# Narrow mixture stages: full tiles in pairs with 64-row transposes, and six zero fills ahead of the ninth tile's load

## What was changed

A narrow mixture's full tiles run through the pair routine of the split tiles: two up products, two down products of the pair four tiles back, the transposes of the rows of the pair four tiles ahead, and those of the inner values of the pair two tiles back, all in pieces of 64 rows. The single-tile routines go. VectorE makes the lists of destinations at the end of a pair. The load queue issues the fills 0 to 5 ahead of load 8 and the fills 6 to 15 behind the loads 14 to 23.

```diff
--- before.py
+++ after.py
@@ -58,18 +58,12 @@
     return full + [(1, 0, m.E, m.FULL)]
 
 
-def pair_turned(m, a):
-
-    first = a + (m.TURNED if a == m.FULL and m.PLACES == 2 else m.PLACES)
-    return range(first, min(a + 2 + m.PLACES, m.TILES))
-
-
 class Moe:
 
-    def __init__(self, experts, hidden, shared, first=0, turned=2, lag=1, out_lag=2, places=2):
+    def __init__(self, experts, hidden, shared, first=0, lag=2, out_lag=4, places=2):
         self.E, self.H, self.SH = experts, hidden, shared
-        self.TURNED, self.LAG, self.OUT_LAG, self.PLACES = turned, lag, out_lag, places
-        assert out_lag >= 2 * lag and out_lag % 2 == 0 and turned <= places
+        self.LAG, self.OUT_LAG, self.PLACES = lag, out_lag, places
+        assert out_lag == 2 * lag and lag % 2 == 0 and places % 2 == 0
         self.FIRST = first
         assert first * P <= 2 * GW * (NG - 1) - experts * (P - 1)
         self.FULL = -(-((2 * T - 1) // HALF - experts) // 2)
@@ -77,12 +71,12 @@
         self.KH = [min(P, hidden - k) for k in range(0, hidden, P)]
         self.REST = hidden - P
         self.PAIRED = self.REST > 0
-        assert self.REST <= HALF and self.FULL % 2 == 0 and experts % 2 == 0
+        assert self.REST <= HALF and self.FULL % 2 == 0 and experts % 2 == 0 and first % 4 == 0
         self.KS = [min(P, shared - k) for k in range(0, shared, P)]
 
 
-MOE0 = Moe(8, 176, 352, lag=2, out_lag=4)
-MOE1 = Moe(16, 128, 128, first=8, turned=3, lag=2, out_lag=4, places=4)
+MOE0 = Moe(8, 176, 352)
+MOE1 = Moe(16, 128, 128, first=8, places=4)
 MAXE = 16
 Q = 32
 
@@ -615,7 +609,7 @@
                     if j == m.FIRST:
                         sp.wait_ge(*s["rows_out"][1](16 * 2 * GT))
                     if j >= R:
-                        sp.wait_ge(*s["r_xT_psum"](j - R + (2 - j % 2 if m.PAIRED else 1)))
+                        sp.wait_ge(*s["r_xT_psum"](j - R + 2 - j % 2))
                         if j % 4 == 0:
                             sp.wait_ge(*s["dest"]((j - R) // 4 + 1))
                     if j < m.FULL:
@@ -645,9 +639,13 @@
                                      ).then_inc(s["rest_in"][q].sem, 16)
 
                 sp.wait_ge(*s["first_starts" if m.FIRST else "starts"](1))
+                cleared = 6 if m.FIRST else 0
                 for j in range(tiles):
+                    if m.FIRST and j == m.FIRST:
+                        for e in range(cleared):
+                            clear_behind(e)
                     load_rows(j)
-                    if R <= j < R + E:
+                    if R + cleared <= j < R + E:
                         clear_behind(j - R)
                     if m.PAIRED and j == R - 1:
                         for p in range(RESTS):
@@ -863,13 +861,6 @@
 
                 places = m.PLACES
 
-                def xT(j):
-                    act.wait_ge(*s["r_xT_psum"](j + 1))
-                    if j >= places:
-                        act.wait_ge(*s["r_up"](j - places + 1))
-                    act.activation(xsT[j % places], of_tile(0, j, D).rearrange("p (k n) -> p k n", k=KD),
-                                   ACT.Copy).then_inc(s["r_xT"].sem, 1)
-
                 def silu(j):
                     act.wait_ge(*s["r_up"](j + 1))
                     if j >= places:
@@ -885,29 +876,21 @@
 
                 def xT_halves(a):
                     act.wait_ge(*s["r_xT_psum"](a + 2))
-                    act.wait_ge(*s["r_up"](a + 2 - places))
+                    if a >= places:
+                        act.wait_ge(*s["r_up"](a + 2 - places))
                     for r, rows in enumerate(HALVES):
                         act.activation(n_xT[a % places // 2][:, :, rows], turned_half(r), ACT.Copy).then_inc(s["r_xT"].sem, 1)
 
-                def full_tile(j):
-                    silu(j)
-                    xT(j + m.TURNED)
-                    if m.LAG > 1 and j == m.FULL - 1:
-                        xT(j + m.TURNED + 1)
-                    if j >= m.OUT_LAG:
-                        y(j - m.OUT_LAG)
-
-                def split_pair(a):
+                def tile_pair(a):
                     b = a + 1
                     silu(a)
                     silu(b)
-                    y(a - m.OUT_LAG)
-                    if m.LAG > 1 and a + m.PLACES < m.TILES:
-                        xT_halves(a + m.PLACES)
-                    elif m.LAG == 1:
-                        for j in pair_turned(m, a):
-                            xT(j)
-                    y(b - m.OUT_LAG)
+                    if a >= m.OUT_LAG:
+                        y(a - m.OUT_LAG)
+                    if a + places < m.TILES:
+                        xT_halves(a + places)
+                    if a >= m.OUT_LAG:
+                        y(b - m.OUT_LAG)
 
                 def turn_pair(p):
                     act.wait_ge(*s["r_xT_psum"](2 * (p + 1)))
@@ -931,12 +914,10 @@
                     for p in range(m.TILES // 2):
                         pair(p)
                 else:
-                    for j in range(m.TURNED):
-                        xT(j)
-                    for j in range(m.FULL):
-                        full_tile(j)
-                    for a in range(m.FULL, m.TILES, 2):
-                        split_pair(a)
+                    for a in range(0, places, 2):
+                        xT_halves(a)
+                    for a in range(0, m.TILES, 2):
+                        tile_pair(a)
                 for j in range(m.TILES - m.OUT_LAG, m.TILES):
                     y(j)
                 for n in range(held_up(s), NG * nk):
@@ -1310,15 +1291,6 @@
 
                 places = m.PLACES
 
-                def xT(j):
-                    q = j % R
-                    pe.wait_ge(*s["row_in"][q](16 * rows_due(m, j, q)))
-                    if j >= 2:
-                        pe.wait_ge(*s["r_xT"](j - 1))
-                    for k in range(KD):
-                        last = pe.transpose(of_tile(0, j, D)[:, k * P:(k + 1) * P], xs[:, q, k * P:(k + 1) * P], ident[:, :])
-                    last.then_inc(s["r_xT_psum"].sem, 1)
-
                 chosen = [{}, {}]
 
                 def experts(which, first, n, at):
@@ -1339,7 +1311,8 @@
                 def xT_halves(a):
                     for j in (a, a + 1):
                         pe.wait_ge(*s["row_in"][j % R](16 * rows_due(m, j, j % R)))
-                    pe.wait_ge(*s["r_xT"](a))
+                    if a:
+                        pe.wait_ge(*s["r_xT"](a))
                     for i in range(2):
                         for k in range(KD):
                             for r, rows in enumerate(HALVES):
@@ -1349,7 +1322,8 @@
 
                 def hid_halves(a):
                     pe.wait_ge(*s["r_hid"](a + 2))
-                    pe.wait_ge(*s["r_hT"](a))
+                    if a:
+                        pe.wait_ge(*s["r_hT"](a))
                     for i in range(2):
                         for r, rows in enumerate(HALVES):
                             last = pe.transpose(bank[4 + r][:, i * HALF:(i + 1) * HALF], hh[(a + i) % places][rows, 0:P],
@@ -1357,7 +1331,7 @@
                     last.then_inc(s["r_hT_psum"].sem, 2)
 
                 def up(j):
-                    pe.wait_ge(*s["r_xT"](j + 2 - j % 2 if m.LAG > 1 and j >= m.FULL + m.PLACES else j + 1))
+                    pe.wait_ge(*s["r_xT"](j + 2 - j % 2))
                     if j >= 2:
                         pe.wait_ge(*s["r_hid"](j - 1))
                     elif nk == 1:
@@ -1368,17 +1342,8 @@
                                              L["w13"][:, k, e, :], start=(k == 0), stop=(k == KD - 1))
                     last.then_inc(s["r_up"].sem, 1)
 
-                def hid(j):
-                    pe.wait_ge(*s["r_hid"](j + 1))
-                    if j >= 2:
-                        pe.wait_ge(*s["r_hT"](j - 1))
-                    for k, kp in enumerate(m.KH):
-                        last = pe.transpose(of_tile(4, j, 2 * P)[0:kp, k * P:(k + 1) * P],
-                                            hh[j % places][:, k * kp:(k + 1) * kp], ident[:, :])
-                    last.then_inc(s["r_hT_psum"].sem, 1)
-
                 def down(j):
-                    pe.wait_ge(*s["r_hT"](j + 2 - j % 2 if m.LAG > 1 and j >= m.FULL - m.LAG else j + 1))
+                    pe.wait_ge(*s["r_hT"](j + 2 - j % 2))
                     if j >= 2:
                         pe.wait_ge(*s["r_y"](j - 1))
                     elif j == 1 and m.FIRST:
@@ -1389,46 +1354,23 @@
                                              L["w2"][k][:, e, :], start=(k == 0), stop=(k == len(m.KH) - 1))
                     last.then_inc(s["r_down"].sem, 1)
 
-                def full_tile(j):
-                    up(j)
-                    if m.FIRST and j == 1:
+                def tile_pair(a):
+                    up(a)
+                    up(a + 1)
+                    if a == 0:
                         tile_lists()
                     for chunk in list_chunks(m):
```

(92 more changed lines are left out.)

## The program it belongs to

```python
# x: 8 sequences of 256 tokens, 256 features (T = 2048 tokens), float32
x = x + 0.5 * moe0(layernorm(x))        # 8 experts, hidden 176, top 2, shared expert
x = x + hgrn(layernorm(x))              # gated linear recurrence over each sequence
x = x + 0.5 * moe0(layernorm(x))
x = x + 0.5 * moe1(layernorm(x))        # 16 experts, hidden 128, top 2, shared expert
x = x + attention(layernorm(x))
x = x + 0.5 * moe1(layernorm(x))
# moe: scores = sigmoid(x @ gate); the 2 best of scores + bias; their scores normalised
#   routed = sum over e of comb[:, e] * ((silu(x @ W1[e]) * (x @ W3[e])) @ W2[e])
#   return routed + (silu(x @ S1) * (x @ S3)) @ S2
```

## Baseline

| | |
|---|---|
| median of 3 runs | 793.18 us (792.14 to 795.75) |
| the profiled execution's own time | 792.63 us |
| its span | 790.7 us |
| TensorE matmul busy | 706.4 us, 89% |
| TensorE weight load busy | 456.5 us, 58% |
| VectorE busy | 450.8 us, 57% |
| ScalarE busy | 388.1 us, 49% |
| GpSimd busy | 297.3 us, 38% |
| granted TensorE clock, mean | 0.967 of full speed |
| DMA | 101.70 MB, mean 129 GB/s |

### One profiled run, no edit

How to read it: one execution, slowest core, us unless ns; L and a number is a source line. 1 busy time by engine, 2 the same in 40 slices (tenths; PEclk the granted TensorE clock), 3 DMA queues, 4 the chain that set the end, 5 groups by cost and what they waited for, 6 DMA issues and landing times. The chain is left out here.

```text
span 790.7 us, 14462 instructions
## 1 busy us (share of the span) xinstructions
PE 706.4 (89%) x4174; PEld 456.5 (58%) x4174; DVE 450.8 (57%) x1794; ACT 388.1 (49%) x952; POOL 297.3 (38%) x314
## 2 busy tenths in 40 slices
PE   5998999989898999999987899997999988789991
PEld 3446666464455456666453587655677755477651
DVE  4562333349956663333388743357997876553338
ACT  3840444325544813344266355536788867445530
POOL 0473243421312670444317745540011223555450
PEclk9999999999999999999997999999999999899997
DMA  8933444361000234544395465444000011456529
GB/s 287 327 115 126 117 133 135 103 212 34 1 1 15 92 114 115 157 126 127 100 396 216 170 181 175 136 131 143 1 1 1 8 51 51 135 163 188 156 87 319
DMA packets 69964, 101.70 MB, mean 129 GB/s; under 512 B 12640, under 2 KB 58912, under 8 KB 69280
## 3 DMA queue, kind: packets, MB, share of 16 engines
q1 hardware_dynamic: 56448, 63.01, 25.9%
q0 software_dynamic: 13440, 37.77, 13.2%
HBM read 57.41 MB, written 43.33 MB: 127 GB/s over the span
## 5 line engine op out<-in xcount | busy, mean ns | idle before, releaser
L688 POOL DMA_INDIRECT f_result_rows<-arena x152 | 146.6, 965 | 184.7 <-ACT arena L884 165.9
L688 POOL DMA_INDIRECT slot_rows<-XN,slots x128 | 124.8, 975 | 134.3 <-DVE slots L1934 79.6
L1177 PE MATMUL bank<-XT,f_s 128*128 128x512 f32 (+1 forms) x256 | 124.4, 634 | 1.4 <-DMA f_s<-in_f_s 0.8
L1452 PE MATMUL bank<-w,arena 128*128 (+1 forms) x352 | 95.7, 474 | 0.0
L877 ACT ACTIVATE arena<-bank 128x128 f32<-128x128 f32 (+1 forms) x152 | 45.1, 297 | 95.4 <-PE bank L1452 56.0
L884 ACT ACTIVATE arena<-bank 128x256 f32<-128x256 f32 x152 | 54.5, 383 | 61.5 <-PE bank L1481 46.7
L1177 PEld LDWEIGHTS bank<-XT,f_s 128*128 128x128 f32 (+1 forms) x256 | 48.1, 197 | 58.4 <-issue 56.2
L1367 PE MATMUL bank<-w,arena 128*64 (+1 forms) x448 | 80.9, 384 | 0.2
L1452 PEld LDWEIGHTS bank<-w,arena 128*128 128x128 f32 (+1 forms) x352 | 49.4, 172 | 28.1 <-issue 8.3
L2224 DVE TENSOR_TENSOR arena<-arena,bank 128x176 f32<-128x176 f32 (+2 forms) x108 | 26.6, 274 | 65.0 <-ACT arena L877 65.0
L1195 PE MATMUL bank<-f_s,arena 128*128 128x256 f32 (+1 forms) x256 | 59.3, 387 | 2.1 <-DVE arena L2018 1.6
(11 more groups left out here) (227 smaller groups left out, 1306.1 us busy)
## 6 DMA issues: line engine op xcount, KB each, us to landing
arena<-slot_rows SPq DMA_DIRECT2D x104, 136.0 KB
XN<-f_result_rows SPq DMA_DIRECT2D x32, 256.0 KB, 5.4
Y<-f_result_rows SPq DMA_DIRECT2D x32, 256.0 KB, 6.1
arena<-slot_rows SPq DMA_DIRECT2D x96, 68.0 KB
w<-in_f_w SPq DMA_DIRECT2D x1, 4096.0 KB, 16.8
slot_rows<-zeros SPq DMA_DIRECT2D x48, 68.0 KB
w<-in_f_w SPq DMA_DIRECT2D x1, 2816.0 KB, 14.0
f_result_rows<-arena POOLq DMA_INDIRECT x152, 2.8
```

The source lines that it names most:

```text
L688: pool.indirect_dma_start(out=dst, out_offset=bass.IndirectOffsetOnAxis(ap=idx, axis=0), in_=src, in_offset=None).then_inc(done.sem, 16)
L1177: last = pe.matmul(bank[b + n % 2][0:kp, :], w[:, k, c * P:c * P + kp], XT[:, k, g * GW:(g + 1) * GW], start=(k == 0), stop=(k == KD - 1))
L1452: last = pe.matmul(of_tile(2, j, 2 * m.H)[lanes], p_xT[p % 2][:, 2 * i + k, lanes], L["w13"][:, k, e, :], start=(k == 0), stop=(k == KD - 1))
```

## Timing with the edit

The kernel now needs 1.3% more time.

The changed kernel took 803.58 us (median of 4 runs, 797.63 to 803.88) against 792.86 us before (792.14 to 795.75): ratio 1.013, 95% interval 1.0092 to 1.0169, so 10.7 us slower. The profiled execution took 803.58 us, its span is 801.8 us against 790.7 us.

What follows compares the result with a forecast made beforehand. TensorE was taken to bound the two narrow mixtures. Later row loads and split-tile waits made the first 1.7 us slower, the second about 0.5; together 2 us on 793.2, less something for early fills: 794.5 us, between 789.5 and 798.

Steps and rivals of the forecast that it cites:

- The price of a pair: TensorE, full tiles of both narrow mixtures: a new pair costs 3.3 us against 3.26, under 1 us lost over both.
- The ninth tile: Ninth row load waits for the first destinations, at 457.8 instead of 456.4 us; TensorE goes on about 2 us later.
- The first split pair: Wait at the first split tile: late destinations hold back tile 20's load; 1.6 us of waiting, against about 1.9 saved.
- The sum: Per mixture 2.0 us later, 1.9 saved, 1.6 new: 1.7 slower, second mixture about 0.5; together 2 us on 793.2.
- The six early fills: Load queue: they fit into the time in which it waits, cost nothing, and free it, taking something off the sum.
- The other side: Queue early enough for no wait at split tiles, half transposes overlap fully: about 787 us; faster by over 0.5%: 0.2.

## Afterwards

### Why the prediction was wrong

The measured cause first. The change moved VectorE's lists of destinations to the end of a pair of tiles. Every fourth row load waits for such a list, so TensorE waited about 2 us at the ninth tile and 2.0 to 2.7 us at the first split pair of each narrow mixture, and its clock fell to half behind three of these four waits. With the lists made early and all else as changed, the kernel took 787.05 us instead of 803.58 us, and 793.09 us was the time of the kernel before beside it.

The prediction said 794.5 us, 789.5 to 798; the time was 803.58 us. Point by point:

- The price of a pair. It was put at 3.3 us, 0.04 more than two single tiles; the trace shows 3.31 us. The figure held, in part by luck: the two up products took 1.83 us and not 1.72, the down products and transposes 1.48 and not 1.58. With early lists and the fills in their old place, so with little but the pairs left of the change, the kernel took 795.48 us, 1.0026 times the time before (1.0001 to 1.0051).
- The ninth tile. The list was expected at 457.8 us, 1.4 us later than before, and came at 458.47; TensorE was expected to go on about 2 us later, and did so 2.33 us later. Of both delays 0.74 us was there before the tiles, so the change itself brought 1.3 and 1.6 us. The mechanism held, and the size in the first mixture was near. For the second mixture the prediction took a smaller loss, which was wrong: near the start of its tiles TensorE was 5.72 us late (700.06 against 694.34 us), and at the transposes of the ninth tile 7.62 us, so 1.9 us were lost there too.
- The first split pair. The prediction saw that late lists hold back tile 20's load, and estimated 1.6 us of waiting. It was 2.67 and 2.00 us. Right in kind, too small. In the first mixture that load went 0.2 us after its list both before and after the change, and the first split load about 9 us later.
- The sum. It added waits only, and this is the step that failed: it took every product to last as long after a wait as before it. The granted clock fell to 0.50, which is 1.2 GHz, behind three of the four long waits, and the same products took 4.40 to 5.42 us instead of 2.79 us. That is 6.2 us of the 11.1 us by which the span grew, and without it the execution would have been at about 797 us. The 4.9 us that are left, against the 1.3 us forecast, are mostly waits, which were put too low. With TensorE given unread products in the long waits and the rest as changed, the products behind those waits ran at the usual speed and the kernel took 799.42 us; the clock then fell at the start of each mixture, and the interval of this time overlaps with that of the changed kernel, so the worth of the clock rests on the 6.2 us counted in the trace.
- The six early fills. They were said to cost nothing and to free the load queue a little. They cost nothing that shows (with all fills behind the loads and the lists late the kernel took 806.75 us), but were worth more than was said: with early lists 787.05 us against 795.48 us with all fills behind the loads.
- The other side. The prediction gave 787 us as the time if no wait is left and the half transposes overlap fully. The kernel with early lists took 787.05 us, but that is luck: most of the waits went, while the pair gained nothing (3.31 us a pair in the changed kernel), so one of the two reasons didn't hold.

The Trainium skill, TensorE: Matmul & The Clock Gate, section "HAM oscillation — how this bites in real kernels", tells of a kernel in which waits on DMA between groups of products bring the clock down, so that each next group starts slow. By that rule, the trace agrees at three of the four waits: the granted clock was 0.50 for 6.8 us around the end of the wait of 2.67 us, and for 3.4 us each after those of 1.98 and 2.00 us. After the wait of 2.07 us it stayed at 1.00.

The Trainium skill, TensorEngine Tiling (Array Packing), section "Key Properties", says that a change of the tiling mode drains the engine. It fits the pair: 0.14 us less for the transposes (0.52 against twice 0.33 in two single tiles), 0.2 us more for the products beside them (2.79 against 2.60). No run here takes the changes of mode away, so that they are the reason wasn't shown.

One number stays unexplained in part: one of the four runs of the changed kernel took 797.63 us at a mean clock of 0.970, the others 803.58 to 803.88 us at 0.959 to 0.963. Fewer falls of the clock would make that difference, but there is no trace of that run.

### What to carry to other kernels

When single steps are merged into pairs, look at what the small work at the end of a step releases, not only at the engine that bounds: lists of four numbers per partition, the first ready 1.7 us and the fourth 4.9 us later than with early lists, cost 16.5 us here (803.58 against 787.05 us). They belong where their inputs are first ready, before the work of the pair. And a wait of about 2 us on the bounding engine should be priced with its echo: behind 8.7 us of long waits the slow products cost another 6.2 us.

### What the runs showed of the hardware that was not expected

- Around the end of waits of 1.98, 2.00 and 2.67 us with TensorE idle, the granted clock fell to half for 3.4, 3.4 and 6.8 us. Waits of 1.11 and 1.35 us in the kernel before were followed by none.
- The length of a wait alone doesn't decide it: 2.32 us at the start of the second mixture in the kernel before left the clock at 1.00, and 2.02 us at the same place, with the long waits filled, was followed by 3.4 us at half. 2.07 us ahead of tile 8 in the changed kernel left the next products at 1.99 us, and 2.06 us at the same place, with only the later lists early, was followed by products of 3.15 us.
- With the long waits filled, the clock no longer fell behind them, but fell once at the start of each mixture, where the changed kernel without the filling kept it at 1.00.
